# Features loaded during the build, a first hop fed in pieces, and one more evacuation on ScalarE

## What was changed

- The last unit of a block of the build (u % 7 == 6) is now copied out by ACT instead of DVE; ACT had units 1, 3 and 5, DVE has 0, 2 and 4 left.
- The features are loaded into their place during the build, by the same queue as the records, ahead of the first block's records; the stage that loaded them is gone.
- The stage of the degree scales is gone. Its operations stand at the head of the hops' stage, and the scaling of the features is cut into five pieces, each ahead of its split; the products that only later steps read come after the splits.
- In every hop the first group's matmuls go by source blocks, five at a time, for all five destination blocks, instead of 20 source blocks and then 5.

```diff
-    by_act = lambda u: u % Q % 2 == 1
+    by_act = lambda u: u % Q % 2 == 1 or u % Q == Q - 1
...
+            full = (B - 1) * P
+            sp.wait_ge(x_zeroed, 1)
+            sp.dma_start(g.x[:, 0:B - 1, :], g.x_in[0:full, :].rearrange("(b p) d -> p b d", p=P)).then_inc(x_in, 16)
+            sp.dma_start(g.x[0:S.last_rows, B - 1, :], g.x_in[full:S.n, :]).then_inc(x_in, 16)
...
+            sp.wait_ge(x_in, 32)
...
-                        for first, last in ((0, B - G), (B - G, B)) if q == 0 else ((0, B),):
+                        for first, last in [(k, k + G) for k in range(0, B, G)] if q == 0 else ((0, B),):
+                            if q == 0:
+                                pe.wait_ge(h_done, n + first // G + 1)
                             for m in range(G):
                                 for k in range(first, last):
-                                    if q == 0 and m == 0 and k % G == 0:
-
-                                        pe.wait_ge(h_done, n + k // G + 1)
...
+            nc.vector.tensor_scalar(clipped[:, 0, :], g.deg[:, 0:B, 1], 1.0, None, ALU.max)
...
+            dve.wait_ge(root_ready, 1)
+            nc.vector.reciprocal(inv[:, :, :], root[:, :, :]).then_inc(scale_steps, 1)
+            dve.wait_ge(scale_steps, 3)
             for q in range(NG):
                 since(dve, h_done, q)
+                blocks = slice(q * G, (q + 1) * G)
+                nc.vector.tensor_tensor(g.hs[:, blocks, :], g.x[:, blocks, :], spread(inv[:, 0, blocks], D), ALU.mult).then_inc(scale_steps, 1)
+                dve.wait_ge(scale_steps, q + 4)
                 split(g.hs[:, q * G:(q + 1) * G, :], parts[0][:, q * G:(q + 1) * G, :, :], first_step)
+
+            nc.vector.tensor_tensor(g.w_inv[:, :], inv[:, 2, :], there[:, :], ALU.mult).then_inc(scale_steps, 1)
+            nc.vector.tensor_scalar(g.hop_last[:, :], inv[:, 1, :], S.keep, None, ALU.mult).then_inc(scale_steps, 1)
+            dve.wait_ge(scale_steps, NG + 5)
+            nc.vector.tensor_tensor(g.hop[:, :], g.hop_last[:, :], inv[:, 0, :], ALU.mult).then_inc(scale_steps, 1)
+            nc.vector.tensor_scalar(g.rest[:, :, :], g.hs[:, :, :], 1.0 - S.keep, None, ALU.mult).then_inc(scale_steps, 1)
+            dve.wait_ge(scale_steps, NG + 7)
...
-            load_features(nc, g, S)
             hop_layer(nc, g, S)
```

More of the change, by code:

```diff
@@ L2001, in send_and_build @@
         attr_stored = [sem("attr_stored_even"), sem("attr_stored_odd")]
+        x_zeroed = sem("x_zeroed")
+        x_in = sem("x_in")
         block = ctx.enter_context(nc.Block())
@@ L2056, in _ @@
         def _(dve):
+            nc.vector.memset(g.x[:, B - 1, :], 0.0).then_inc(x_zeroed, 1)
             nc.vector.tensor_scalar(later, g.iota_free[:, :], g.iota_part[:, 0:1], None, ALU.is_gt).then_inc(own, 1)
@@ L2300, in hop_layer @@
         g.hop_last = sb("hop_last", [P, B])
-        degree_scales(nc, g, S, "")
+        clipped = sb("clipped", [P, 3, B])
+        root = sb("root", [P, 3, B])
+        inv = sb("inverse_root", [P, 3, B])
+        there = sb("has_weight", [P, B])
         counts = g.counts_sb
@@ L2314, in hop_layer, with _ @@
         first = sem("first_split_steps")
+        scale_steps = sem("scale_steps")
+        clip_ready = sem("clipped_ready")
+        root_ready = sem("roots_ready")
         block = ctx.enter_context(nc.Block())
+        @block.scalar
+        def _(act):
+            act.wait_ge(clip_ready, 1)
+            nc.scalar.activation(root[:, :, :], clipped[:, :, :], ACT.Sqrt).then_inc(root_ready, 1)
         def place(m):
@@ L2362, in _ @@
             dve.sem_inc(read, 2)
+            nc.vector.tensor_scalar(clipped[:, 0, :], g.deg[:, 0:B, 1], 1.0, None, ALU.max)
+            nc.vector.tensor_scalar(clipped[:, 1, :], g.deg[:, 0:B, 2], 1.0, None, ALU.max)
+            nc.vector.tensor_scalar(there[:, :], g.deg[:, 0:B, 0], 0.0, None, ALU.is_gt).then_inc(scale_steps, 1)
+            dve.wait_ge(scale_steps, 1)
+            nc.vector.tensor_tensor(clipped[:, 2, :], g.deg[:, 0:B, 0], there[:, :], ALU.mult).then_inc(scale_steps, 1)
+            dve.wait_ge(scale_steps, 2)
+            nc.vector.scalar_tensor_tensor(out=clipped[:, 2, :], in0=clipped[:, 2, :], scalar=1.0, in1=there[:, :],
+                                           op0=ALU.add, op1=ALU.subtract).then_inc(clip_ready, 1)
+            dve.wait_ge(root_ready, 1)
+            nc.vector.reciprocal(inv[:, :, :], root[:, :, :]).then_inc(scale_steps, 1)
+            dve.wait_ge(scale_steps, 3)
             for q in range(NG):
                 since(dve, h_done, q)
+                blocks = slice(q * G, (q + 1) * G)
+                nc.vector.tensor_tensor(g.hs[:, blocks, :], g.x[:, blocks, :], spread(inv[:, 0, blocks], D), ALU.mult).then_inc(scale_steps, 1)
+                dve.wait_ge(scale_steps, q + 4)
                 split(g.hs[:, q * G:(q + 1) * G, :], parts[0][:, q * G:(q + 1) * G, :, :], first_step)
+            nc.vector.tensor_tensor(g.w_inv[:, :], inv[:, 2, :], there[:, :], ALU.mult).then_inc(scale_steps, 1)
[4 more added lines that the diff above has]
+            dve.wait_ge(scale_steps, NG + 7)
             def group(w, p, q, last=False):
@@ L3317, in graph_network @@
         constants(nc, g, S)
-        with ExitStack() as ctx1, ExitStack() as ctx2:
+        with ExitStack() as ctx0, ExitStack() as ctx1, ExitStack() as ctx2:
+            g.x = ctx0.enter_context(nc.sbuf_tensor("fast_x", [P, B, D], F32, side="right"))
             right = lambda name, shape, dt=F32: ctx1.enter_context(nc.sbuf_tensor("build_" + name, shape, dt, side="right"))
@@ L3332, in graph_network @@
                 by_bucket(nc, g, S, ctx1, ctx2)
+            ctx0.close()
             with nc.Else():
@@ L3352, in by_bucket @@
             build_memory.close()
-            g.x = right("fast_x", [P, B, D])
             g.hs = right("hop_hs", [P, B, D])
             g.w_inv = right("fast_w_inv", [P, B])
-            load_features(nc, g, S)
             hop_layer(nc, g, S)
```

## The computation

```python
norm_src = jnp.clip(deg_out, 1.0) ** (-0.5)
norm_dst = jnp.clip(deg_in, 1.0) ** (-0.5)
h0 = h = features
for _ in range(10):
    msg = (h * norm_src[:, None])[src]
    agg = jax.ops.segment_sum(msg, dst, num_segments=n)
    h = 0.9 * (agg * norm_dst[:, None]) + 0.1 * h0
...
x = _layernorm(x + h, axis=-1)
```

## Where the time went without the edit

| what | value |
|---|---|
| time, median of 3 runs | 3062.42 us (3058.4 to 3063.3) |
| the profiled execution's own time | 3067.29 us |
| its span, mean granted TensorE clock | 3062.3 us, 0.895 |
| the build's units run | from about 347 to 763 us |
| in the 180 us of 520 to 700 us: busy | DVE 172.92, PE 155.59, ACT 149.15 us |
| matmul records in those 180 us | 2079, of the 189 that a block has by the code |
| idle of PE in 300 to 762 us before the attribute transposes (L2255), for DVE | 24.9 us, 25 times |
| idle of PE in 300 to 762 us before the transposes (L2265), for the copy of L2146 | 16.5 us, 24 times |
| idle of DVE in 300 to 762 us before the one-hots (L2155), for PE | 15.5 us, 18 times |
| idle of PE in 784 to 1327 us before the hops' matmuls (L2335), for DVE's parts | 25.9 us, 4 times, longest 21.0 |
| first operation of the degree scales | 775.57 us |

### Its profile

The page is one execution under the profiler, slowest core; times in us unless marked ns, Lnnn a source line. Parts: engine busy times, 40 slices in busy tenths (PEclk is TensorE's granted clock), DMA queues, the critical chain, the costliest instruction groups (busy, mean ns, idle before and its releaser), DMA issues. The chain is left out here.

```text
span 3062.3 us, 85211 instructions
## 1 busy us (share of the span) xinstructions
PE 2448.9 (80%) x31941; PEld 2202.3 (72%) x31942; DVE 2063.4 (67%) x5176; ACT 842.3 (28%) x2428; POOL 613.9 (20%) x1022
## 2 busy tenths in 40 slices
PE   2011488888699999957799998999998999938996
PEld 2011488878699999942799998999997999923445
DVE  6899899999444444321788887788887998830002
ACT  0000378888000000000434333333333333300001
POOL 0077777771000000000012112111211010000000
PEclk7555689999799999979799999999999999969996
DMA  1255366676000000058233332333332333248871
GB/s 49 80 162 160 107 219 226 219 237 226 23 2 2 2 2 2 1 229 343 98 121 114 124 126 102 128 126 123 114 122 99 131 137 136 102 175 361 343 316 40
DMA packets 119318, 415.61 MB, mean 136 GB/s; under 512 B 32508, under 2 KB 57912, under 8 KB 96312
## 3 DMA queue, kind: packets, MB, share of 16 engines
q1 hardware_dynamic: 49954, 319.48, 27.7%
q10 hardware_dynamic: 55846, 91.91, 8.4%
q0 software_dynamic: 13312, 1.30, 0.6%
HBM read 318.82 MB, written 93.79 MB: 135 GB/s over the span
## 5 line engine op out<-in xcount | busy, mean ns | idle before, releaser
L2863 PE MATMUL e_z_ps<-e_weighted_hot,e_edge 128*128 128x128 f32 x3900 | 555.9, 284 | 29.8 <-PE e_edge_ps L2849 15.5
L3066 DVE TENSOR_SCALAR e_weighted_hot<-iota_free,att_dst_loc,e_attention 128x128 f32<-128x128 f32 x1950 | 564.4, 351 | 1.2 <-ACT e_attention L2941 0.6
L2843 PE MATMUL e_edge_ps<-e_node_parts,e_hot_in 128*128 128x128 bf16 (+1 forms) x5850 | 540.7, 220 | 11.2 <-POOLq L3032 10.4
L2863 PEld LDWEIGHTS e_z_ps<-e_weighted_hot,e_edge 128*128 128x128 f32 x3900 | 481.3, 193 | 41.3 <-issue 23.9
L2846 PE MATMUL e_edge_ps<-e_node_parts,e_hot_in 128*128 (+1 forms) x5850 | 490.5, 193 | 0.0
L2047 POOL DMA_INDIRECT bucket_slots<-sent_rec,sent_index x416 | 427.2, 1027 | 271.6 <-DVE sent_index L2099 145.0
L2843 PEld LDWEIGHTS e_edge_ps<-e_node_parts,e_hot_in 128*128 128x128 bf16 x5850 | 395.5, 99 | 21.6 <-POOLq L3032 11.8
L2938 ACT COPY e_edge<-e_edge_ps 128x256 f32<-128x256 f32 (+1 forms) x525 | 187.6, 357 | 718.8 <-DVE e_scored L3053 669.4
L2846 PEld LDWEIGHTS e_edge_ps<-e_node_parts,e_hot_in 128*128 128x128 bf16 x5850 | 357.6, 98 | 0.0
L2335 PE MATMUL chip_hop_ps<-fast_parts_even,counts_on_chip 128*128 128x192 bf16 x3125 | 266.0, 249 | 36.4 <-DVE fast_parts_even L2353 25.9
L2335 PEld LDWEIGHTS chip_hop_ps<-fast_parts_even,counts_on_chip 128*128 128x128 bf16 x3125 | 262.9, 99 | 39.4 <-issue 30.5
(11 more groups left out here) (300 smaller groups left out, 3252.0 us busy)
## 6 DMA issues: line engine op xcount, KB each, us to landing
e_hot_in<-hot_rows SPq DMA_DIRECT2D x75, 1664.0 KB, 6.5
by_norm_rows<-weight_rows SPq DMA_DIRECT2D x57, 1600.0 KB, 21.2
by_weight_rows<-weight_rows SPq DMA_DIRECT2D x25, 1600.0 KB, 23.3
hot_rows<-build_hot_out ACTq DMA_DIRECT2D x150, 256.0 KB
weight_rows<-build_w_out ACTq DMA_DIRECT2D x150, 256.0 KB
send_keys<-key_rows SPq DMA_DIRECT2D x16, 1664.0 KB
e_attr_in<-attr_cols SPq DMA_DIRECT2D x75, 224.0 KB, 7.0
bucket_slots<-sent_rec,sent_index POOLq DMA_INDIRECT x416
```

The costliest lines, as they stand in the source:

```text
L2843: nc.tensor.matmul(place[:, D:3 * D], hot_at(r, 0, j), of(j if j < B else b, k, slice(D, 3 * D)), start=(t % 2 == 0 and k == 0), stop=Fals ...
L2863: mm = nc.tensor.matmul(z_ps[:, r, 0:P], edge[:, q, t, :], weighted[:, q, t, :], start=(q == 0 and t == 0), stop=(4 * q + t == J - 1))
L3066: ins = nc.vector.tensor_scalar(weighted[:, q, t, :], g.iota_free[:, :], w.dst_loc[:, bass.ds(tile, 1)], att[:, q, t:t + 1], ALU.is_equal, ...
```

## Expected

DVE was taken to set the build's pace (busy 172.92 of 180 us), with one serial chain between build and hops. 3062.4 - 13 (chain) + 20 (build) = 3069 us, range 3054 to 3081 us.

## Measured

New time over old: 1.0063, so slower.

The changed kernel takes 3083.4 us (median of 4 runs, 3080.17 to 3084.98) against 3062.86 us of the kernel before (4 runs, 3058.4 to 3067.1): the ratio is 1.0063, 95% interval 1.0049 to 1.0077. It is slower by about 20 us. The forecast had the direction, but its 3069 us and its upper end of 3081 us were too low.

The account below looks back on a forecast made before the run.

Parts of the forecast that it names:

- the chain between build and hops gives back 13 us: Build's end to first group's sum, 34.8 us: load goes, five pieces overlap with PE, ending at 21 to 22 us.
- ACT's longer tail: At the end of the build, the last copy, now on ACT, lengthens ACT's work by up to 0.9 us.
- the new order brings nothing in later hops: From the second hop on PE has no gaps, so reordering the first group's matmuls saves nothing there.
- DVE must wait at the boundary for PE, by way of ACT: Block boundary: ACT's late copy delays PE's transposes, so DVE's end-unit copy starts 0.65 us later, its saved copy already counted.
- Its three terms, 569.65 + 0.8 + 0.9: Block boundary: ACT's attribute copy at 569.65, 0.8 us, then 0.9 of its 1.01 us copy; PE starts at about 571.5.
- PE is about 0.95 us later, which shows where DVE waits for PE in the unit after. 25 blocks at 0.65 to 0.95 us are 16 to 24 us: Build: PE's boundary delay makes DVE wait in the next unit too; 0.65 to 0.95 us a block, 16 to 24 us.
- The other side that was named: Build: idle time absorbs the boundary delay, DVE saves 0.6 us a block, 15 us; 3034 us; faster overall given 0.23.

## Review

### Why the prediction was right in its direction and too small in its size

**The main cause.** The build makes its matrices in 25 blocks of seven units each; the first, short one is the end unit. With the copy of a block's last unit on ACT, PE idles 2.3 us at each of the 24 block boundaries (0.7 us before), because ACT reaches that copy only behind the next block's cast and attribute copy. The two buffers of the transposes alternate, so the next block's end unit cannot be transposed meanwhile. The wait delays DVE, and it is followed by the lower of TensorE's two clock levels, which delays DVE again. A block takes 1.28 us longer in the mean (17.92 against 16.64 us), 30.9 us over the first 24 blocks, and the last block 2.1 us: 33 us over 24 boundaries. With that copy put back on DVE, and all else of the change kept, the kernel took 3047.57 us (ratio 0.9945) in place of 3083.4 us (ratio 1.0063). With ACT taking that copy ahead of the cast and the attribute copy, it took 3032.68 us (ratio 0.9893).

**Right: the chain between build and hops gives back 13 us.** It gave 14.3: 6.25 us for the load that is gone and 8.05 us for the features scaled and split in five pieces that PE takes one by one, with the new order of the first group's matmuls. ACT's longer tail, forecast as up to 0.9 us, was worth at most 0.3: from the degrees to the next stage it took 5.67 us, against 769.02 - 763.65 = 5.37.

**Right: the new order brings nothing in later hops.** From the first group's sum to the last it was 519.3 us against 520.1.

**Right in mechanism: DVE must wait at the boundary for PE, by way of ACT.** The forecast was that PE starts on the end unit 1.46 us later and that DVE's copy of it comes 0.65 us later. (Its three terms, 569.65 + 0.8 + 0.9, give 571.35 and not the 571.5 that it goes on with; in the changed kernel PE started 0.15 us after the end of ACT's copy.) PE started 2.99 us after the end unit's one-hots against 1.43, which is 1.56 us later. At the full clock DVE's copy came 3.41 us after the end unit's one-hots, against 2.66 before: 0.75 us. The mean over all blocks was 0.80, since in some of them PE's transposes of the end unit were slow too and it came after 3.60 us.

**Wrong: "PE is about 0.95 us later, which shows where DVE waits for PE in the unit after. 25 blocks at 0.65 to 0.95 us are 16 to 24 us".** The build lost 33 us (30.9 + 2.1), over 24 boundaries and not 25, which is 1.4 us at each. This is the step that failed: the term was sized as a delay of PE at an unchanged clock. But the longer idle time also lowers the clock, as filling it shows. Before, the low clock followed 15 of 24 boundaries; now it followed all 24, the build's granted clock went from 0.92 to 0.88, and DVE's wait for PE's weight matmuls from 0.61 to 1.01 us a block. With matmuls that nothing reads put into the wait, and all else of the changed kernel kept, the granted clock was 0.99 and the block took 16.73 us. PE was as late as in the changed kernel, but this wait of DVE was left in one block of 24, the first, which has no boundary in front of it: PE's lateness alone did not show in the unit after. The eight blocks of the kernel before that kept their clock took 16.0 us in the mean (15.80 to 16.33); a usual block of the run with the busy PE took 16.6 us. With the copy back on DVE, the blocks that kept their clock took 15.9 us. Those 0.6 to 0.7 us are the loss by the order alone, about the 0.65 us that was forecast. The rest of the block's 1.28 us, some 0.6 to 0.7 us, is put down to the clock: low-clock blocks cost the mean period of the kernel before 0.64 us (16.64 - 16.0) and that of the changed kernel about 1.3 us (17.92 - 16.6). The Trainium skill, on its page "TensorE: Matmul & The Clock Gate", section "HAM oscillation — how this bites in real kernels", describes tiles each of which starts at the low clock because of a wait in front of it, there a wait for a DMA. This trace agrees in that the wait for ACT was followed by the low clock at 24 of 24 boundaries; but at 14 of them the end unit's four transposes, the first work after the wait, still took 0.38 to 0.40 us as at the full clock (0.58 to 0.59 us at the other ten), and the low level came with the unit after.

**The other side that was named** (the saved copy of 0.6 us a block comes through, 3034 us) was real, but it needs the copy in another place. The saving is about 0.5 us a block: with ACT taking the copy first, the part up to DVE's copy of the end unit fell from 2.64 to 2.19 us. With a copy in mid-block (that of the fifth unit) moved to ACT instead and the last unit's back on DVE, a usual block took 15.37 us against the 15.90 us of the kernel with only the copy back on DVE, and the kernel took 3027.89 us. ACT had room for a fourth copy: it was busy for 342 to 349 us of the 24 block periods (379 to 430 us) in all four kernels that give it one, 342 us in the fastest and 349 us in the slowest.

**What stays open.** The two sets of runs differ in the kernel before by 2.7 us in the median (3062.86 and 3065.53), so the 36 us between the changed kernel and that with the copy back on DVE holds some 3 us of doubt; by the traces, their builds end at 797.74 and 758.70 us. The counts of low-clock blocks come from one execution of each kernel, and they vary where the order at the boundary is the same: 15 boundaries in the kernel before and 10 in that with the copy back on DVE. The kernel before with matmuls put into PE's wait, which would show what its own low-clock boundaries cost, was not run.

### What to carry to other kernels

When work moves from a busy engine to one with idle time, count not its length but what stands before it in the new engine's order, and who waits for its end: a copy that frees a buffer belongs ahead of every wait for the next round. A stall of TensorE that is short by itself can be paid a second time in the clock of the matmuls behind it, so look at the granted clock of the stretch and at one known group of matmuls in each round; many small waits were cheaper here than one of 2.3 us.

### What the runs showed of the hardware that was not expected

- An idle time of 2.2 to 2.3 us in front of the end unit's transposes (with another of 0.3 to 1.1 us and seven transposes of the attributes, 0.56 us, shortly ahead of it) was followed by the low clock at 24 of 24 boundaries. Waits of 0.3 to 1.1, 0.6 to 0.7 and 0.5 us near each other, in the kernel before, were followed by it at 15 of 24.
- 36 matmuls without a purpose, 2.17 us of them in each block, made the kernel about 1.2% faster than the same kernel without them (ratios 0.9937 and 1.0063, each to the kernel before in its own set of runs).
- A DVE copy between the one-hots and the product that reads them costs less than its length. At one boundary of the changed kernel the product starts 1.25 us after the one-hots without a copy between (768.38 - 767.13) and 1.74 us after them with one (771.74 - 770.00): the copy of 0.68 us adds 0.49 us.
